# Two gather loops of a graph network: when each pair of gathers may start, by the sums of the slots some supersteps back

## The chip, the cores and the metric

The kernel runs on one core of one Trainium2 chip. The metric is the device time of one execution in microseconds (us); lower is better. A core has TensorE (PE: matmuls, PEld: their weight loads), VectorE (DVE), ScalarE (ACT), GpSimd (POOL) and SyncE (SP), each with its own stream of instructions, and DMA queues that they issue to. They wait for each other by counting semaphores alone.

## The reference, cut to what matters

A graph has 12500 nodes with 64 values each and 200000 edges, sorted by the node they point to (`dst`); `src` is random. Two layers run, each followed by a residual sum and a layer norm over the 64 values.

```python
src = jax.random.randint(..., (200000,), 0, 12500)
dst = (12500 * jax.random.uniform(..., (200000,)) ** 2.0).astype(int32)   # then sorted
# layer 0, u has one row for all nodes
msg = relu(concat([x[dst], x[src], edge_attr, u[dst]]) @ W1 + b1)
agg = segment_sum(msg, dst, 12500)
x = layernorm(x + relu(concat([x, agg, u]) @ W2 + b2))
# layer 1, Z = x @ fc_weight for each of 8 edge types
e = relu(sum(concat([Z[src, type], Z[dst, type]]) * attn[type]))
ex = exp(e - segment_max(e, dst)[dst])
x = layernorm(x + segment_sum(ex / segment_sum(ex, dst)[dst] * Z[src, type], dst))
```

The square in `dst` puts many edges on the first nodes and few on the last.

## The kernel before, in words

**Tiles and slots.** The edges are cut into 1563 **tiles** of 128 edges (`NT`), the nodes into 98 **blocks** of 128 nodes (`NB`). A tile whose edges point into two blocks is worked on twice, once for each block; such a piece of work is a **slot**. There are at most 1563 + 97 slots, padded to 1664 (`NS`). Eight tiles or eight slots are a **superstep** (`O = 8`): 196 supersteps of tiles (`TO`), 208 of slots (`SO`). At first, tile t is slot t; each block border passed adds a slot, so a tile's first slot runs ahead of its number by up to 97. How much is known only on the chip: the phase ahead of the first loop counts it on PE and DVE (`w` plus `pre` is the number of slots before each tile, L769 to L771) and writes tables of registers' values to one partition of `A.tabs`, by way of DRAM (L796 to L804, L536 to L542).

**Gathers.** For each tile, POOL issues one indirect DMA (L453) that fetches 128 rows of 64 (first loop, `Btab`) or 67 floats (second loop, `Ztab`), one per edge, by `src`, into a ring of 184 places (`RING`, 23 supersteps). `gathers` (L435 to L457) is the whole program of POOL in both loops. Its order of waits: at L446, the first loop stops at superstep 10 until the phase ahead has finished with the part of the ring that it borrows (`T["a"]`); from superstep 23 on, at j = 0 (L448), gathers wait until `used` says that superstep s-10 of the slots is through (first loop: `S["full"]`, raised by DVE at L853; second loop: `S["s"]`, raised by PE at L1345); at j = 2, 4, 6 (L451) they wait for the sums of superstep s-11 of the slots up to that j (`S["acc"]`, raised by DVE at each L846 or L1432). After j = 3, L442 waits until the superstep before has landed and counts it for the readers.

**First loop** (`phase_layer0`, L711 and L865, 208 supersteps). PE multiplies one-hot matrices by the block's part of the message (L719) and adds the edge attributes (L724), and raises `m0` and `m1`. DVE makes the one-hots of the next superstep (L830, L834), reduces PE's parts (L873, in two halves), adds the gathered rows (L853, which raises `full` and waits for `landed` by a register, L849), adds per slot (L859), and ACT applies relu (L632). PE multiplies the messages by the one-hot (L732) and raises `s`; DVE adds these products to the block's sum, slot by slot (L846), two supersteps later, one sum between every two of L859.

**Second loop** (`phase_layer1`, L1348 and L1446). In the order of PE: transposes of the scores (L1329, raises `x`), the scores of two supersteps on (L1318, L1323, which read the ring and wait for `landed`, L1320), products with the gathered rows (L1344, two halves that raise `s0` and `s`), and the maxima spread to the edges (L1335) between the halves. On DVE: the scores (L1388), one-hots (L1377 to L1382), then the maxima of a superstep (L1402, which waits for `x`, and L1405 to L1419) woven with the sums of the superstep three before it (L1432, eight per superstep), in this order: L1402 first, then a sum, then a step of the maxima, and so on.

Of the kernel before, what the change touches and what calls it, by code (L numbers as in the profile page):

```python
# [5 lines left out]
F32 = mybir.dt.float32  # L6
BF16 = mybir.dt.bfloat16
I32 = mybir.dt.int32
ALU = mybir.AluOpType
# [4 lines left out]
P = 128  # L14
# [8 lines left out]
O = 8  # L23
TO = -(-NT // O)
# [3 lines left out]
NS = SO * O  # L28
SC = NS // P
RT = 23  # L30
G = 4
WX = 4
PER = P // O
# [400 lines left out]

def gathers(e, A, ring, table, idx, s_g, landed, used, summed, free={}):  # L435

    tiles = lambda s: min(NT - s * O, O)


    def counted(s):  # L440
        e.wait_ge(s_g[s % len(s_g)], 16 * sum(tiles(i) for i in range(s % len(s_g), s + 1, len(s_g))))
        e.sem_inc(landed, 1)  # L442

    for t in range(NT):
        s, j = divmod(t, O)
        if s in free and j == 0:  # L446
            e.wait_ge(*free[s])
        if s >= RT and j == 0:  # L448
            e.wait_ge(used, s - RT + BEHIND + 1)

        if s >= RT and j in (2, 4, 6):  # L451
            e.wait_ge(summed, O * (s - RT + BEHIND - 1) + j)
        e.indirect_dma_start(out=ring[:, place(t), :], out_offset=None, in_=table[:, :],  # L453
                             in_offset=bass.IndirectOffsetOnAxis(ap=idx[:, t:t + 1], axis=0)).then_inc(s_g[s % len(s_g)], 16)
        if s and j == min(3, NT - s * O - 1):
            counted(s - 1)
    counted(TO - 1)  # L457
# [11 lines left out]
def phase_layer0(nc, A):  # L469
# [3 lines left out]
    with ExitStack() as ctx:  # L473
# [20 lines left out]

        rowi = msg[0:SC, :, :, :].rearrange("p a j d -> p (a j d)")[:, 0:3 * P + PER * WX].bitcast(I32)
        rowx = rowi[:, 3 * P:3 * P + PER * WX].rearrange("p (s w) -> p s w", w=WX)
        bf0, bl0, nt, w, nrel, n2, negm, h2, nb128 = (sb("t_" + n, [P, SC], F32) for n in (
            "first last count scan before longer middle half block").split())
# [16 lines left out]
        pR = pM[0:SC, 0, :].rearrange("p (r k) -> p r k", r=4)  # L515
        pR2 = pM[0:SC, 1, 0:2 * P].rearrange("p (r k) -> p r k", r=2)
        pL = [pM[:, 1 + i, :].bitcast(BF16).rearrange("p (m k) -> p m k", k=P) for i in range(2)]
        pY = lambda g: pM[:, 3 if g % 2 == 0 else 0, :].rearrange("p (m k) -> p m k", k=P)
        A3v = A.A3[:, 0:NB, :].rearrange("p (q h) c -> p q h c", h=2)
        names = "oht oh c m0 m1 full pre msg s acc landed".split()  # L520
        S = {n: sem("l0_" + n) for n in names}
# [9 lines left out]
        def _(e):  # L531
# [9 lines left out]
            e.dma_start(wrow[0:1, :, :].rearrange("a (c s) w -> a c (s w)", c=SC), A.rows_d[:, 2 * P:3 * P].unsqueeze(0)).then_inc(T["table"], 16)  # L541
            e.dma_start(xrow[0:1, :, :].rearrange("a (c s) w -> a c (s w)", c=SC), A.rows_d[:, 3 * P:].unsqueeze(0)).then_inc(T["table"], 16)  # L542
            e.wait_ge(T["ix"], 1)
# [3 lines left out]
            e.wait_ge(T["drow"], 16)  # L547
            e.wait_ge(T["table"], 64)

# [23 lines left out]
        @block.gpsimd  # L573
        def _(e):
            gathers(e, A, ring, A.Btab, idx, s_g, S["landed"], S["full"], S["acc"], {XT0 // O: (T["a"], len(CHUNKS))})

# [58 lines left out]
        def _(e):  # L635
# [52 lines left out]
            for r in range(2):  # L688
                last = e.transpose(pR2[:, r, :], rowsf[:, 4 + r, :], A.ident[:, :])
            last.then_inc(T["rowt"], 1)  # L690
            multiplied(2)
# [15 lines left out]
            e.wait_ge(T["parts"], len(CHUNKS))  # L707
            e.wait_ge(T["table"], 64)
            e.wait_ge(T["dl"], 2)
# [26 lines left out]
        def _(e):  # L736
# [33 lines left out]
            done(e.tensor_tensor(out=w[:, :], in0=w[:, :], in1=tot, op=ALU.subtract))  # L770
            done(e.tensor_tensor(out=nrel[:, :], in0=w[:, :], in1=pre, op=ALU.add))  # L771
            done(e.tensor_tensor(out=nrel[:, :], in0=nrel[:, :], in1=A.k128[:, :], op=ALU.subtract))
            done(e.scalar_tensor_tensor(out=negm[:, :], in0=n2[:, :], scalar=-0.5, in1=nrel[:, :], op0=ALU.mult, op1=ALU.subtract))
# [28 lines left out]
            e.tensor_copy(rowx[:, :, 1:2], by(pR2[:, 0, :])[:, :, O - 1:O])  # L802
            e.tensor_copy(rowx[:, :, 2:3], by(pR2[:, 1, :])[:, :, O - 1:O])
            e.memset(rowx[:, :, 3:4], 0).then_inc(T["rowi"], 1)  # L804
            remainder(0)
# [17 lines left out]
            e.wait_ge(T["dl"], 2)  # L823
            e.wait_ge(T["table"], 64)
            e.tensor_copy(iota, A.iota[:, 0:P]).then_inc(s_io, 1)
# [401 lines left out]
def phase_layer1(nc, A):  # L1227

    QO, QT, QV = 7, 5, 4
    with ExitStack() as ctx:  # L1230
# [30 lines left out]
        pB = [pair[1][:, 512 - 3 * O:512].rearrange("p (j c) -> p j c", c=3) for pair in p_s]  # L1261
        names = "oht e ev ohe x m3 b ed ohx s0 s acc dve act ex ty landed".split()
        S = {n: sem("l1_" + n) for n in names}
# [10 lines left out]
        @block.gpsimd  # L1274
        def _(e):
            gathers(e, A, ring, A.Ztab, idx, s_g, S["landed"], S["s"], S["acc"])

# [302 lines left out]
def build(nc, A):  # L1580
    with ExitStack() as ctx:
# [35 lines left out]
        A.idx0 = sb("idx0", [P, NTP], I32)  # L1617
        A.s_typ = ctx.enter_context(nc.semaphore("typ_loaded"))

        A.s_xc = [ctx.enter_context(nc.semaphore(f"x_chunk{i}")) for i in range(len(CHUNKS))]  # L1620
# [81 lines left out]
```

## Time and profile before

| | |
|---|---|
| Time, median of 3 runs | 5584.88 us (5583.66 to 5586.26) |
| Profiled execution: its time, its span | 5585.71 us, 5584.0 us |
| Busy, of the span | PE 55%, PEld 50%, DVE 53%, ACT 23%, POOL 54% |
| Granted TensorE clock, mean | 0.519 of full speed |
| Gathers | 1563 in each loop, 947 ns (median) each |
| First loop, first to last L853 | 182.4 to 2849.4 us |
| Second loop, first to last L1402 | 3053.0 to 5528.6 us |

No engine is busy for much more than half of the time, so the shares say little; the loops have to be read superstep by superstep. The busy time of POOL is that of the gathers' issue alone, not of their transfers. "Remote" as a releaser means that the signal's sender isn't seen in the profile at that time; "issue" that nothing the profile shows was waited for.

### The profile page before, as it was taken

The page shows a single profiled execution, that of the slowest core. Times are in us where ns is not written, and L with a number is a line of the kernel's source. Part 1 is how long each engine was busy: PE and PEld are TensorE (multiplying, and loading weights), DVE is VectorE, ACT ScalarE, POOL GpSimd, SP SyncE. Part 2 cuts the span into 40 slices and gives each one's busy share as a digit, 9 for nine tenths or more (in the row PEclk, how much of TensorE's full clock was granted, in tenths as well). Part 3 has the DMA queues.
Part 4 walks back from the last instruction along what each step waited for, and adds up shares of the span by engine and source line. Part 5 has one row for each costly group of instructions (what it writes and reads, how often), then busy time and mean ns, then how long its engine had stood idle before and what let it go on. Part 6 is the DMA issues. An engine that isn't in the chain of part 4 may idle for free. (4 is left out here: it accounts for less than half of the span.)

```text
span 5584.0 us, 71029 instructions
## 1 busy us (share of the span) xinstructions
PE 3080.6 (55%) x17849; PEld 2768.8 (50%) x17849; DVE 2980.1 (53%) x9486; ACT 1278.0 (23%) x4180; POOL 3034.1 (54%) x3265
## 2 busy tenths in 40 slices
PE   2265555455555555545784066555555656655576
PEld 1264444444444444444772055555555555555565
DVE  1265554455555555555773065555555555555567
ACT  0100000000000000000022044444444444444455
POOL 5525555555555555555215706666666666666631
PEclk5555555555555555555566555555555555555555
DMA  3211111111111111111125101111111111111111
GB/s 115 82 45 51 46 53 53 45 51 46 54 52 45 52 46 53 52 44 52 53 100 181 28 27 46 47 47 47 47 47 47 47 47 47 47 47 47 47 38 32
DMA packets 172540, 300.15 MB, mean 54 GB/s; under 512 B 71719, under 2 KB 78235, under 8 KB 158844
## 3 DMA queue, kind: packets, MB, share of 16 engines
q0 software_dynamic: 100032, 105.03, 9.8%
q1 hardware_dynamic: 70662, 188.25, 9.4%
q8 instruction: 173, 2.83, 0.2%
q10 hardware_dynamic: 1462, 2.30, 0.1%
q14 instruction: 211, 1.73, 0.1%
HBM read 260.36 MB, written 34.99 MB: 53 GB/s over the span
## 5 line engine op out<-in xcount | busy, mean ns | idle before, releaser
L453 POOL DMA_INDIRECT ring<-Btab,idx x1563 | 1486.5, 951 | 1214.7 <-DVE XA L846 610.3
L453 POOL DMA_INDIRECT ring<-Ztab,idx x1563 | 1479.9, 947 | 922.2 <-issue 400.0
L719 PE MATMUL p_m<-A,oht 128*128 x1664 | 438.3, 365 | 1061.8 <-DVE full L853 1023.5
L1344 PE MATMUL p_s<-ring,ohx 128*128 x3328 | 808.9, 420 | 191.2 <-issue 187.2
L732 PE MATMUL p_s<-msg,oh 128*128 128x64 f32 x3328 | 763.8, 418 | 178.2 <-issue 137.0
L1344 PEld LDWEIGHTS p_s<-ring,ohx 128*128 128x128 f32 x3328 | 738.8, 325 | 214.4 <-issue 214.1
L732 PEld LDWEIGHTS p_s<-msg,oh 128*128 128x128 f32 x3328 | 731.0, 329 | 204.8 <-issue 204.5
L873 DVE TENSOR_REDUCE p_t<-p_m 128x256 f32<-128x768 f32 x416 | 380.0, 958 | 817.4 <-remote 809.6
L719 PEld LDWEIGHTS p_m<-A,oht 128*128 128x128 bf16 x1664 | 237.6, 145 | 1153.8 <-issue 1109.8
L1402 DVE TENSOR_REDUCE mslot<-p_x 128x8 f32<-128x1024 f32 x208 | 254.7, 1225 | 896.8 <-remote 882.6
L632 ACT ACTIVATE msg<-p_t 128x512 f32<-128x512 f32 x208 | 124.2, 597 | 2552.7 <-issue 2161.9
L724 PE MATMUL p_m<-W1c,eaT 65*128 65x128 f32 x1664 | 572.6, 448 | 0.0
L1293 ACT ACTIVATE ohe<-oh,ev 128x128 f32<-128x128 bf16 x1664 | 505.2, 386 | 163.0 <-issue 104.1
L1432 DVE SCALAR_TENSOR_TENSOR XA<-XA,ff,p_s 128x65 f32 x1664 | 467.8, 281 | 130.4 <-issue 59.6
L1287 ACT ACTIVATE ohx<-oh,ex 128x128 f32<-128x128 bf16 x1664 | 508.9, 388 | 0.0
L724 PEld LDWEIGHTS p_m<-W1c,eaT 65*128 65x128 f32 x1664 | 455.8, 334 | 7.2 <-issue 0.4
L1318 PE MATMUL p_e<-S,oht 128*128 x1664 | 207.9, 189 | 399.3 <-issue 368.4
L830 DVE TENSOR_TENSOR oh<-p_i,dstl 128x1024 f32<-128x1024 f32 x208 | 253.2, 1217 | 314.9 <-remote 255.3
L1329 PE MATMUL p_x<-ident,ohe 128*128 128x128 f32 x1664 | 398.2, 418 | 1.8 <-issue 1.8
L859 DVE TENSOR_TENSOR p_t<-p_t,full 128x64 f32<-128x64 f32 x1664 | 386.0, 233 | 13.3 <-issue 7.5
L846 DVE TENSOR_TENSOR XA<-XA,p_s 128x64 f32 x1664 | 366.6, 220 | 37.6 <-issue 9.7
L1323 PE MATMUL p_e<-ring,ident_h 128*128 x1664 | 212.2, 185 | 285.5 <-issue 281.6
(211 smaller groups left out, 2716.4 us busy)
## 6 DMA issues: line engine op xcount, KB each, us to landing
drow<-drow_d SPq DMA_DIRECT2D x104, 1024.0 KB
eaT<-in_eaT_in SPq DMA_DIRECT2D x208, 128.0 KB
Ztab<-Z_stage SPq DMA_DIRECT2D x49, 536.0 KB, 5.1
ring<-Btab,idx POOLq DMA_INDIRECT x1563
ring<-Ztab,idx POOLq DMA_INDIRECT x1563
xTB<-in_xTB_in SPq DMA_DIRECT2D x7, 448.0 KB, 4.0
Btab<-B_stage SPq DMA_DIRECT2D x7, 448.0 KB, 6.0
ring<-in_xTA_in SPq DMA_DIRECT2D x7, 448.0 KB, 4.2
```

Of the source, the lines that this page charges most:

```text
L453: e.indirect_dma_start(out=ring[:, place(t), :], out_offset=None, in_=table[:, :], in_offset=bass.IndirectOffsetOnAxis(ap=idx[:, t:t + 1], ...
L719: e.matmul(parts(j), OHT[:, s % 2, j, :], A.A3[:, bass.ds(b, 1), :].rearrange("p a c -> p (a c)"), start=True, stop=True)
L724: last = e.matmul(own(j // 2), eaT[:, s % QE, j // 2, :], A.W1c2[:, :], start=True, stop=True)
L732: last = e.matmul(pS[r % 2][:, j, :], OH[:, r % QO, j, :], msg[:, r % 2, j, :], start=True, stop=True)
L846: e.tensor_tensor(out=acc, in0=acc, in1=pS[s % 2][:, j:j + 1, :], op=ALU.add).then_inc(S["acc"], 1)
L859: ins = e.tensor_tensor(out=pT[:, j:j + 1, :], in0=pT[:, j:j + 1, :], in1=full[:, bass.ds(t, 1), :], op=ALU.add)
L873: e.tensor_reduce(out=pT[:, h * H:(h + 1) * H, :], in_=half(h), axis=AXX, op=ALU.add).then_inc(T["dve"], 1)
L1287: ins = e.activation(OHx[:, o, j, :], OH[:, s % QO, j, :], ACT.Copy, scale=ex[:, o, j:j + 1])
L1293: ins = e.activation(OHe[:, s % 2, j, :], OH[:, s % QO, j, :], ACT.Relu, scale=ev[:, s % QV, j:j + 1])
L1329: last = e.transpose(pX[:, j, :], OHe[:, s % 2, j, :], A.ident[:, :])
L1344: last = e.matmul(pS[s % 2][h][:, j % 4, :], OHx[:, s % 2, j, :], ring[:, bass.ds(t, 1), 0:D + 1], start=True, stop=True)
L1432: e.scalar_tensor_tensor(out=acc, in0=acc, scalar=ff[:, s % QV, j:j + 1], in1=pS[s % 2][j // 4][:, j % 4:j % 4 + 1, :], op0=ALU.mult, op1= ...
```

## The change

A third row of `A.tabs` gets, for each superstep of tiles, its first slot (`vrow`), by one more transpose on PE, one more copy on DVE and one more small DMA of SP; SP, PE and DVE wait for a count of 80 in place of 64 for it. In `gathers`, the waits for sums at j = 2, 4, 6 by constants go. In their place every gather with an even j from superstep 10 on waits until the sum of slot `vrow[s - lead] + j` is done, with `lead` 7 in the first loop and 10 in the second. The value comes from registers, which POOL loads for eight supersteps at a time, and each such wait raises a semaphore `near`. The wait for `used` stays. In the first loop a further stop is added at superstep 7, until the first `full`.

```diff
-def gathers(e, A, ring, table, idx, s_g, landed, used, summed, free={}):
-
+def gathers(e, A, ring, table, idx, s_g, landed, used, summed, near, name, lead, first, free={}):
+
+    regs = [e.alloc_register(f"{name}{i}") for i in range(O)]
     tiles = lambda s: min(NT - s * O, O)
...
         if s >= RT and j == 0:
             e.wait_ge(used, s - RT + BEHIND + 1)
 
-        if s >= RT and j in (2, 4, 6):
-            e.wait_ge(summed, O * (s - RT + BEHIND - 1) + j)
+        if s >= first and j % 2 == 0:
+            i = (s - first) % O
+            if i == 0 and j == 0:
+                n = min(O, TO - s)
+                e.reg_load(regs[0:n], A.vrow[0:1, s - lead:s - lead + n])
+            e.wait_ge(summed, e.snap(regs[i], min_val=0, max_val=NS) + (j + 1)).then_inc(near, 1)
         e.indirect_dma_start(out=ring[:, place(t), :], out_offset=None, in_=table[:, :],
...
-            e.dma_start(xrow[0:1, :, :].rearrange("a (c s) w -> a c (s w)", c=SC), A.rows_d[:, 3 * P:].unsqueeze(0)).then_inc(T["table"], 16)
+            e.dma_start(xrow[0:1, :, :].rearrange("a (c s) w -> a c (s w)", c=SC), A.rows_d[:, 3 * P:3 * P + PER * WX].unsqueeze(0)).then_inc(T["table"], 16)
+            e.dma_start(A.vrow.rearrange("a (c s) -> a c s", c=SC), A.rows_d[:, 3 * P + PER * WX:].unsqueeze(0)).then_inc(T["table"], 16)
...
-            e.wait_ge(T["table"], 64)
+            e.wait_ge(T["table"], 80)
...
-            gathers(e, A, ring, A.Btab, idx, s_g, S["landed"], S["full"], S["acc"], {XT0 // O: (T["a"], len(CHUNKS))})
+            gathers(e, A, ring, A.Btab, idx, s_g, S["landed"], S["full"], S["acc"], S["near"], "l0pg", 7, 10, {7: (S["full"], 1), XT0 // O: (T["a"], len(CHUNKS))})
...
             for r in range(2):
-                last = e.transpose(pR2[:, r, :], rowsf[:, 4 + r, :], A.ident[:, :])
-            last.then_inc(T["rowt"], 1)
+                e.transpose(pR2[:, r, :], rowsf[:, 4 + r, :], A.ident[:, :])
+            e.transpose(pR2[:, 2, :], tbef[:, :], A.ident[:, :]).then_inc(T["rowt"], 1)
...
-            done(e.tensor_tensor(out=nrel[:, :], in0=w[:, :], in1=pre, op=ALU.add))
-            done(e.tensor_tensor(out=nrel[:, :], in0=nrel[:, :], in1=A.k128[:, :], op=ALU.subtract))
+            done(e.tensor_tensor(out=tbef[:, :], in0=w[:, :], in1=pre, op=ALU.add))
+            done(e.tensor_tensor(out=nrel[:, :], in0=tbef[:, :], in1=A.k128[:, :], op=ALU.subtract))
...
+            e.tensor_copy(rowi[:, 3 * P + PER * WX:].unsqueeze(2), by(pR2[:, 2, :])[:, :, 0:1])
...
-            gathers(e, A, ring, A.Ztab, idx, s_g, S["landed"], S["s"], S["acc"])
+            gathers(e, A, ring, A.Ztab, idx, s_g, S["landed"], S["s"], S["acc"], S["near"], "l1pg", 10, 10)
...
+        A.vrow = A.tabs[96:97, 0:SC * PER]
```

## Rows read from the trace of the kernel before

**Rows 1.** One line's instructions: L853 and L1402, once per superstep, by stretch (duration ns, first to last start).

```profile
L853 DVE TENSOR_TENSOR full<-p_m,ring x14: 677/690/692, 182.4 to 389.2; 128x512 f32 x14
...
L853 DVE TENSOR_TENSOR full<-p_m,ring x173: 677/691/693, 396.1 to 2701.8; 128x512 f32 x173
...
L853 DVE TENSOR_TENSOR full<-p_m,ring x21: 677/691/692, 2708.7 to 2849.4; 128x512 f32 x21
...
L1402 DVE TENSOR_REDUCE mslot<-p_x x13: 1215/1224/1226, 3256.9 to 3348.6; 128x8 f32<-128x1024 f32 x13
...
L1402 DVE TENSOR_REDUCE mslot<-p_x x174: 1223/1225/1227, 3356.0 to 5394.0; 128x8 f32<-128x1024 f32 x174
...
  remote: 777.1, 172
...
L1402 DVE TENSOR_REDUCE mslot<-p_x x18: 1216/1224/1226, 5401.7 to 5528.6; 128x8 f32<-128x1024 f32 x18
```

**Rows 2.** The same view of the gathers, L453, by stretch.

```profile
L453 POOL DMA_INDIRECT ring<-Btab,idx x80: 943/947/2037, 31.5 to 132.2; - x80
...
L453 POOL DMA_INDIRECT ring<-Ztab,idx x184: 943/947/1196, 2997.5 to 3227.0; - x184
...
L453 POOL DMA_INDIRECT ring<-Ztab,idx x1379: 942/947/1070, 3354.5 to 5389.3; - x197
```

**Rows 3.** Timeline of POOL, first loop (start us, us, engine, line; idle before, releaser).

```profile
1496.77 0.94 POOL L453 DMA_INDIRECT ring<-Btab,idx  x1 [6.90 <-DVE XA L846]
...
1515.52 0.94 POOL L453 DMA_INDIRECT ring<-Btab,idx  x1 [0.30 <-issue]
1523.50 0.94 POOL L453 DMA_INDIRECT ring<-Btab,idx  x1 [7.04 <-DVE XA L846]
```

**Rows 4.** Timeline of DVE, first loop.

```profile
1519.48 1.83 DVE L873 TENSOR_REDUCE p_t<-p_m 128x256 f32<-128x768 f32 x2 [4.76 <-remote]
...
1522.60 0.21 DVE L846 TENSOR_TENSOR XA<-XA,p_s 128x64 f32 x1
...
1523.01 0.22 DVE L846 TENSOR_TENSOR XA<-XA,p_s 128x64 f32 x1
...
1527.16 1.82 DVE L873 TENSOR_REDUCE p_t<-p_m 128x256 f32<-128x768 f32 x2
1528.89 0.68 DVE L853 TENSOR_TENSOR full<-p_m,ring 128x512 f32 x1
```

**Rows 5.** Timeline of POOL, second loop.

```profile
4004.48 0.95 POOL L453 DMA_INDIRECT ring<-Ztab,idx  x1 [2.10 <-remote]
...
4013.24 0.94 POOL L453 DMA_INDIRECT ring<-Ztab,idx  x1 [0.30 <-issue]
4016.34 0.94 POOL L453 DMA_INDIRECT ring<-Ztab,idx  x1 [2.16 <-remote]
```

**Rows 6.** Timeline of DVE, second loop.

```profile
4016.20 1.23 DVE L1402 TENSOR_REDUCE mslot<-p_x 128x8 f32<-128x1024 f32 x1 [4.59 <-remote]
4017.34 0.27 DVE L1432 SCALAR_TENSOR_TENSOR XA<-XA,ff,p_s 128x65 f32 x1
...
4017.77 0.28 DVE L1432 SCALAR_TENSOR_TENSOR XA<-XA,ff,p_s 128x65 f32 x1
```

**Rows 7.** Timeline of PE, second loop.

```profile
4007.98 1.95 PE L1344 MATMUL p_s<-ring,ohx 128*128 x8
4009.73 1.91 PE L1329 MATMUL p_x<-ident,ohe 128*128 128x128 f32 x8
...
4015.89 0.18 PE L1318 MATMUL p_e<-S,oht 128*128 x1 [1.25 <-issue]
```

**Rows 8.** Timeline of DVE after the streak that opens the second loop.

```profile
3254.62 0.36 DVE L1388 TENSOR_TENSOR prod<-p_e,ty 128x192 f32<-128x192 f32 x1 [21.08 <-remote]
```

**Rows 9.** Busy time in two stretches (us; busy us and count per engine; TensorE clock, DMA).

```profile
310.00:390.00 80.00, 75.22 (x352) 69.33 (x350) 74.50 (x230) 6.57 (x11) 0.00 (x0) 0.50 0.13 45
390.00:2704.00 2314.00, 1209.27 (x5544) 1101.86 (x5544) 1198.19 (x3641) 103.31 (x173) 1309.95 (x1379) 0.50 0.18 50
```

More of the change, by code:

```diff
@@ L493, in phase_layer0 @@
         rowsf = sb("rows_f", [P, 6, SC], F32)
-        rowi = msg[0:SC, :, :, :].rearrange("p a j d -> p (a j d)")[:, 0:3 * P + PER * WX].bitcast(I32)
+        rowi = msg[0:SC, :, :, :].rearrange("p a j d -> p (a j d)")[:, 0:3 * P + PER * WX + PER].bitcast(I32)
         rowx = rowi[:, 3 * P:3 * P + PER * WX].rearrange("p (s w) -> p s w", w=WX)
+        tbef = sb("t_slot", [P, SC], F32)
         bf0, bl0, nt, w, nrel, n2, negm, h2, nb128 = (sb("t_" + n, [P, SC], F32) for n in (
@@ L515, in phase_layer0 @@
         pR = pM[0:SC, 0, :].rearrange("p (r k) -> p r k", r=4)
-        pR2 = pM[0:SC, 1, 0:2 * P].rearrange("p (r k) -> p r k", r=2)
+        pR2 = pM[0:SC, 1, 0:3 * P].rearrange("p (r k) -> p r k", r=3)
         pL = [pM[:, 1 + i, :].bitcast(BF16).rearrange("p (m k) -> p m k", k=P) for i in range(2)]
@@ L519, in phase_layer0 @@
         A3v = A.A3[:, 0:NB, :].rearrange("p (q h) c -> p q h c", h=2)
-        names = "oht oh c m0 m1 full pre msg s acc landed".split()
+        names = "oht oh c m0 m1 full pre msg s acc landed near".split()
         S = {n: sem("l0_" + n) for n in names}
@@ L707, in _ @@
             e.wait_ge(T["parts"], len(CHUNKS))
-            e.wait_ge(T["table"], 64)
+            e.wait_ge(T["table"], 80)
             e.wait_ge(T["dl"], 2)
@@ L823, in _ @@
             e.wait_ge(T["dl"], 2)
-            e.wait_ge(T["table"], 64)
+            e.wait_ge(T["table"], 80)
             e.tensor_copy(iota, A.iota[:, 0:P]).then_inc(s_io, 1)
@@ L1261, in phase_layer1 @@
         pB = [pair[1][:, 512 - 3 * O:512].rearrange("p (j c) -> p j c", c=3) for pair in p_s]
-        names = "oht e ev ohe x m3 b ed ohx s0 s acc dve act ex ty landed".split()
+        names = "oht e ev ohe x m3 b ed ohx s0 s acc dve act ex ty landed near".split()
         S = {n: sem("l1_" + n) for n in names}
@@ L1692 @@
     A.drow_d = dr("drow_d", (NS, P), BF16)
-    A.rows_d = dr("rows_d", (SC, 3 * P + PER * WX), I32)
+    A.rows_d = dr("rows_d", (SC, 3 * P + PER * WX + PER), I32)
     A.ix1_d = dr("ix1_d", (P, NTP), I32)
```

## Prediction

> **What bounds the kernel now.** I first read the stretches of busy time, to compare supersteps beside gathers with supersteps without them; then the counts of one instruction per superstep; then both loops instruction by instruction on POOL, DVE and PE.
>
> A superstep of the first loop takes (2849.4 - 2708.7) / 20 = 7.0 us while POOL issues nothing, and (2701.8 - 396.1) / 172 = 13.4 us beside gathers; a superstep of the second takes (3348.6 - 3256.9) / 12 = 7.6 us without and (5394.0 - 3356.0) / 173 = 11.8 us with [rows 1]. So the gathers set the time, yet POOL is not full: a gather starts every (1515.52 - 1496.77) / 15 = 1.25 us, eight take 10 us, and 1379 of the second loop's 1563 (as many of the first's) are issued beside supersteps [rows 2, 3]. The rest is idle time of POOL with a fixed pattern.
>
> **First loop** [rows 3, 4]: POOL issues 16 gathers without a break (1496.77 to 1516.46) and then idles 7.04 us, until a sum of DVE (L846) opens the next wait. DVE passes one superstep beside such a streak (L853 at 1528.89 beside the streak from 1523.50) and then stands still, "remote" (4.76 us before the L873 of 1519.48 alone). L873 goes on at 1519.48, 3.02 us after the last gather's end; 3.75 us later the second sum is done, and 0.27 us later POOL starts. Period: 3.02 + 3.75 + 0.27 + 19.69 = 26.73 us for two supersteps.
>
> **Second loop** [rows 5, 6, 7]: a streak has 8 gathers. PE issues the transposes for the maxima (L1329) by 4011.64, but DVE's L1402, which needs them, starts at 4016.20, 2.02 us after the streak's end (4014.18); so in 172 of 174 supersteps, "remote" [rows 1]. PE itself crawls at the end, 1.25 us before one small matmul. So while gathers stream, PE's signals come out late, and in a bunch shortly after the streak. The rows show this, not its cause. POOL starts at 4016.34, with PE's signal and ahead of every sum: L448 to L452 let gathers 0 and 1 of a superstep go by the count of `S["s"]`, which PE raises, and the waits at j = 2, 4, 6 ask for sums a superstep older. Period 0.14 + 9.70 + 2.02 = 11.86 us.
>
> **The change, part by part.** *How many gathers run where.* Now each loop has superstep s of the tiles wait for superstep s-10 of the slots; the tiles run out 22 supersteps of slots before the end, and 11 + 21 supersteps of the first loop (the 14 up to 389.2 less three beside the second streak, and the last 21) and 13 + 18 of the second pass without gathers [rows 1]. After the change gathers follow the slot of their tile to the end. There are 1660 slots for 1563 tiles, so a superstep of slots brings 1483 / 196 = 7.57 gathers (1483 tiles from superstep 10 on; the 185th superstep of tiles starts near slot 1567, an estimate from the destinations' square law, so 196 supersteps of sums have gathers behind them).
>
> *First loop, ahead of it.* 56 gathers run ahead of the stop for the first `full`, instead of 80. PE and DVE's sorting stands behind that streak, which took (133.2 - 31.5) / 80 = 1.27 us each [rows 2]: 24 x 1.27 = 30 us earlier, so the first L853 comes at 182.4 - 30 = 152. Then 24 gathers stream (30 us, and 4 us until PE's signals are back), and supersteps pass at 7.0 us until the third one's sums, near 211 us.
>
> *First loop, steady.* The wait that opens a streak is still one on L846: the first sum instead of the second for even first slots (0.41 us sooner), the second for odd ones. Two supersteps still fit into a streak, as the second one's sums fall 7 us after the first's. Period 3.02 + 3.54 + 0.27 + 19.69 = 26.5 us for 16, and 25.4 us for 15.1 gathers; 98 of them are 2490 us. Then 6 supersteps of 7.0 us and one restart of 3 us: the last L853 at 211 + 2490 + 45 = 2746, against 2849.4 [rows 1]. **First loop and what is ahead of it: -103 us.**
>
> *Second loop, start.* 80 gathers stream instead of 184: 2997.5 + 100 = 3097.7. After a streak of 8, 16 and 184 the signals are back after 2.0, 3.0 and 26.7 us (the last from 3227.95 to 3254.62) [rows 2 to 6, 8]: about 1 us + 0.14 us per gather, 12 us for 80. L1402 goes on at 3110, the third from there is at 3126, and the first sum at 3127.5 starts the steady stretch (now: 3354.5).
>
> *Second loop, steady.* Here the wait changes its nature. Gather 0 now waits for the **sum** of the first slot of the tile superstep ten back, which stands behind L1402 on DVE. From L1402's start the first sum is done after 1.41 us, the second after 1.85 [rows 6]; with the 0.27 us of the first loop POOL starts at 1.68 or 2.12, mean 1.90 us, where it now starts at 0.14. Does the next L1402 still stand behind the streak? Its signal rides on the last L1329, whose issue ends 7.2 us after POOL's start now, and 5.0 to 5.4 us after it then. In the first loop signals pass early in a streak: DVE's two L873 from 1527.16 on follow theirs without a gap, 4.6 us after POOL's start at most [rows 3, 4]. In the second, the `S["s"]` of the L1344 that ends at 4009.93, 5.4 us after POOL's start, is stuck: POOL has it only at 4016.34 [rows 5, 7]. I take "stuck", by the row of the same loop at the same distance. Period 1.90 + 7.57 x 1.25 - 0.30 + 1.96 = 13.0 us; 196 are 2548 us. Then 8 supersteps of 7.5 us. Last L1402: 3127.5 + 2548 + 60 = 5736, against 5528.6 [rows 1]. **Second loop: +207 us.** What is queued behind POOL's wait are only further gathers; who waits for them (L849, L1320) needs them about five supersteps later, so none starves.
>
> *Small parts.* The added wait by register, its increment and a load of eight registers per eight supersteps are issued while POOL's queue still holds gathers: waits already stand in front of every second gather, and the gap stays 0.30 us [rows 5]. I take 0; the upper end is one further 0.30 us per pair where that cover is gone, 2 x 742 x 0.30 = 445 us, and it would show as gaps of 0.6. The extra transpose, copy and small transfer ahead of the first loop stand behind the streak: 0, at most 3 us, one restart.
>
> *A rule against the trace.* DVE's work per superstep is 74.5 / 11 = 6.77 us without gathers and 1198 / 173 = 6.93 us beside them [rows 9]; the 6.3 us between the two superstep times are waiting. The Trainium skill, "GPSIMD Engine Reference", Key points, says that GpSimd shares its SBUF interfaces with VectorE, with contention beside instructions in a 2-port mode or with two SBUF inputs. By that alone a gather would cost the same wherever it runs, and the sum would be near 0 in place of +104 us. The trace leaves it 0.16 of the 6.3 us.
>
> **Sum.** -103 + 207 = +104 us on the profiled execution (5585.7 us, span 5584.0), which is 0.8 us above the median of the runs: 5689, or **5688 us** against 5584.88.
>
> **Rivals.** 1. *The second loop keeps its rhythm* (ends faster): L1402 is released early enough that POOL's idle time stays 2.1 us. Period 11.86 - 0.54 = 11.3 us, last L1402 at 3127.5 + 2215 + 60 = 5403, so -126, with the first loop -229: 5356. For it: all of the room at both ends of the loops is then won. Against: the sums come after L1402, and L1402 came after the streak in nearly all supersteps [rows 1]. Chance 0.13.
>
> 2. *The second loop falls into the first loop's pairs* (faster): as POOL starts 1.8 us later, PE's L1329 slips out before the signals stick, DVE sums once more beside the streak, and it grows to 15 gathers. Period per two supersteps 1.90 + 18.6 + 2.9 = 23.4 us, 98 of them 2293: -48, together -151: 5434. It decides at one point, whether signals still pass 5.0 to 5.4 us into a streak. Chance 0.14.
>
> 3. *Half way* (within 0.2% or a little faster): signals trickle out while gathers stream (one matmul after 1.25 us at the end of a streak, [rows 7]), and L1402 comes before the streak's end plus 2 us. Period 12.2 to 12.5: 5530 to 5590. Chance 0.09.
>
> 4. *The first loop loses its pairs* (much slower): POOL's start 0.4 us sooner makes PE's second signal (m1) stick, and each superstep pays the 6.8 us of idle time alone: 196 x 16.0 = 3140 instead of 2490: 6340. Against: even a late signal only has to come before the streak ends. Chance 0.03.
>
> 5. *Nothing moves*: a gather costs what it adds to DVE's instructions beside it (6.93 against 6.77 us per superstep) and its own 1.25 us of POOL, so the same 1563 gathers cost the same wherever they run: 5570 to 5590. Against: the waiting is 40 times that. Chance 0.04.
>
> **Numbers.** The forecast has 0.57. Its own range is 5600 to 5770: periods of 12.6 to 13.4 us in the second loop, 60 to 140 us from the first. For 8 in 10 the range reaches down over rivals 3 and 2: 5420 to 5770; rival 1, rival 4 and the extra gap stay outside. A difference within 0.2% (11 us) can't be told from no change here. Slower: 0.57 + 0.03 and some of rival 3 = 0.62; same: 0.06; faster: 0.13 + 0.14 and the rest of 3 = 0.32.
>
> **What would show it.** Right: POOL's first gather of a superstep in the second loop comes 1.7 to 2.1 us after L1402's start and behind an L1432, POOL idles 3.7 us there, L1402 recurs every 13 us, and no stretch of 15 supersteps without gathers is left; the first loop ends near 2750 us. Wrong: streaks of 15 in the second loop, L1402 every 11 to 12 us, gaps of 0.6 us between gathers, or streaks of 8 in the first loop.

## The result, and the profile after

| | before | after |
|---|---|---|
| Time, median (lowest to highest) | 5584.77 us (5583.66 to 5586.26) | 5698.13 us (5685.48 to 5702.73), 4 runs each |
| Ratio | | 1.0199, 95% interval 1.0186 to 1.0211 |
| Profiled execution: time, span | 5585.71, 5584.0 us | 5696.78, 5695.1 us |

The change makes the kernel slower by 113 us, or 2.0%; 5688 us was forecast. In the new kernel the gathers are L458, the first loop's `full` L861 (L853 before), its sums L854 (L846), its reduces L881 (L873), the second loop's transposes L1337 (L1329), maxima L1410 (L1402) and sums L1440 (L1432).

One line's instructions by stretch, after (duration in ns, first to last start); they answer [rows 1, 2]:

```profile
L861 DVE TENSOR_TENSOR full<-p_m,ring x6: 681/692/693, 148.1 to 207.1; 128x512 f32 x6
...
L861 DVE TENSOR_TENSOR full<-p_m,ring x195: 675/691/693, 214.0 to 2742.7; 128x512 f32 x195
...
L861 DVE TENSOR_TENSOR full<-p_m,ring x7: 681/685/692, 2749.6 to 2795.4; 128x512 f32 x7
...
L1410 DVE TENSOR_REDUCE mslot<-p_x x195: 1204/1225/1226, 3069.8 to 5557.5; 128x8 f32<-128x1024 f32 x195
...
  remote: 699.1, 142
...
L1410 DVE TENSOR_REDUCE mslot<-p_x x10: 1224/1225/1226, 5564.8 to 5639.4; 128x8 f32<-128x1024 f32 x10
...
L458 POOL DMA_INDIRECT ring<-Btab,idx x56: 943/947/2030, 31.2 to 101.9; - x56
...
L458 POOL DMA_INDIRECT ring<-Btab,idx x24: 942/947/948, 149.1 to 177.9; - x24
...
L458 POOL DMA_INDIRECT ring<-Ztab,idx x80: 943/947/1164, 2944.5 to 3043.6; - x80
```

A **streak** is here a row of gathers with no gap above 0.6 us between them, twice the usual gap of 0.30. Both long stretches without gathers are gone: the first loop's supersteps beside gathers are 195 now, the second's 195, and only 7 and 10 pass without. The first loop ends 54 us earlier (2795.4 against 2849.4), the second takes 165 us longer: its end moves by 5639.4 - 5528.6 = 111 us in spite of the 54. A superstep of the second loop beside gathers takes (5557.5 - 3069.8) / 194 = 12.82 us, against 11.8 before [rows 1].

The timeline of POOL, after, where a streak opens (start us, us, engine, line; idle before, releaser), first loop, then second:

```profile
263.12 0.95 POOL L458 DMA_INDIRECT ring<-Btab,idx  x1 [6.86 <-DVE XA L854]
265.92 0.97 POOL L458 DMA_INDIRECT ring<-Btab,idx  x1 [1.86 <-DVE XA L854]
...
1507.35 0.95 POOL L458 DMA_INDIRECT ring<-Btab,idx  x1 [6.91 <-DVE XA L854]
...
1535.20 0.95 POOL L458 DMA_INDIRECT ring<-Btab,idx  x1 [8.15 <-DVE XA L854]
...
1559.41 0.94 POOL L458 DMA_INDIRECT ring<-Btab,idx  x1 [7.00 <-DVE XA L854]
...
4020.59 0.94 POOL L458 DMA_INDIRECT ring<-Ztab,idx  x1 [3.88 <-DVE XA L1440]
...
4034.13 0.95 POOL L458 DMA_INDIRECT ring<-Ztab,idx  x1 [3.84 <-DVE XA L1440]
...
4045.27 0.95 POOL L458 DMA_INDIRECT ring<-Ztab,idx  x1 [1.44 <-DVE XA L1440]
...
4061.86 0.94 POOL L458 DMA_INDIRECT ring<-Ztab,idx  x1 [6.90 <-DVE XA L1440]
```

The timeline of DVE, after, second loop:

```profile
4018.39 1.23 DVE L1410 TENSOR_REDUCE mslot<-p_x 128x8 f32<-128x1024 f32 x1 [6.36 <-remote]
...
4019.53 0.27 DVE L1440 SCALAR_TENSOR_TENSOR XA<-XA,ff,p_s 128x65 f32 x1
...
4031.93 1.22 DVE L1410 TENSOR_REDUCE mslot<-p_x 128x8 f32<-128x1024 f32 x1 [6.25 <-remote]
...
4042.61 1.23 DVE L1410 TENSOR_REDUCE mslot<-p_x 128x8 f32<-128x1024 f32 x1 [3.36 <-remote]
```

And of PE, after, in the same two supersteps:

```profile
4023.78 1.91 PE L1337 MATMUL p_x<-ident,ohe 128*128 128x128 f32 x8
...
4037.31 1.91 PE L1337 MATMUL p_x<-ident,ohe 128*128 128x128 f32 x8
```

The new wait is where it was expected: a streak of the second loop opens on a sum (L1440), 4020.59 - 4018.39 = 2.20 us after the maxima, where it opened 0.14 us after them [rows 5, 6]. Two things are not as expected. The first sum ends at 4019.53 + 0.27 = 4019.80, so POOL starts 0.79 us after it, not 0.27. And the next maxima don't always wait for the streak's end: the transposes end 5.1 us into both streaks (4025.69 and 4039.22), yet the maxima follow 11.34 us into the one (4031.93) and 8.48 us into the other (4042.61).

### The profile page after: what moved, and what is told of

Same layout as the page of the kernel before. It is cut to its first block and busy times, and to the rows that moved or that the text cites. A ratio compares the mean times of both kernels' runs of the same rounds, so it can differ in the third digit from the quotient of the medians.

```text
span 5695.1 us, 74049 instructions
## 1 busy us (share of the span) xinstructions
PE 3152.9 (55%) x17850; PEld 2799.8 (49%) x17850; DVE 2982.9 (52%) x9487; ACT 1282.4 (23%) x4180; POOL 3031.5 (53%) x3265
## 5 line engine op out<-in xcount | busy, mean ns | idle before, releaser
L458 POOL DMA_INDIRECT ring<-Btab,idx x1563 | 1485.1, 950 | 1267.6 <-DVE XA L854 789.0
L458 POOL DMA_INDIRECT ring<-Ztab,idx x1563 | 1480.8, 947 | 1160.9 <-DVE XA L1440 774.3
L1410 DVE TENSOR_REDUCE mslot<-p_x 128x8 f32<-128x1024 f32 x208 | 254.5, 1224 | 790.3 <-remote 733.8
L881 DVE TENSOR_REDUCE p_t<-p_m 128x256 f32<-128x768 f32 x416 | 380.2, 957 | 468.7 <-remote 466.9
L1440 DVE SCALAR_TENSOR_TENSOR XA<-XA,ff,p_s 128x65 f32 x1664 | 468.3, 281 | 128.9 <-DVE XA L1440 66.0
L1337 PE MATMUL p_x<-ident,ohe 128*128 128x128 f32 x1664 | 415.8, 417 | 94.7 <-issue 89.7
L1343 PE MATMUL p_s<-m,oht 128*128 128x3 bf16 x1664 | 79.0, 169 | 606.1 <-DVE m L1427 552.1
L1337 PEld LDWEIGHTS p_x<-ident,ohe 128*128 128x128 f32 x1664 | 351.1, 235 | 116.7 <-issue 116.7
L1343 PEld LDWEIGHTS p_s<-m,oht 128*128 128x128 bf16 x1664 | 72.7, 111 | 640.1 <-DVE m L1427 582.3
```

Source lines behind the costliest of these rows:

```text
L881: e.tensor_reduce(out=pT[:, h * H:(h + 1) * H, :], in_=half(h), axis=AXX, op=ALU.add).then_inc(T["dve"], 1)
L1337: last = e.transpose(pX[:, j, :], OHe[:, s % 2, j, :], A.ident[:, :])
L1410: step(e.tensor_reduce(out=ms[:, :], in_=pX[:, :, :], axis=AXX, op=ALU.max))
L1440: e.scalar_tensor_tensor(out=acc, in0=acc, scalar=ff[:, s % QV, j:j + 1], in1=pS[s % 2][j // 4][:, j % 4:j % 4 + 1, :], op0=ALU.mult, op1= ...
```

## The experiments

All of them have one register operation more between three loads and the waits that use the value (the larger of the value and a lower bound: `held` in the diffs); the two made from the kernel before, before_apart and before_pause, have it at two loads, those of DVE and PE. They ran in three sets: `control` to `before_apart`, `pe_gate_second` to `pe_gate_first`, and the rest. The kernel before took 5584.3 us in the first set, 5635.8 and 5634.4 us in the others, so kernels of different sets are compared by their ratios to it, or by traces of one set. The ratio is the rougher of the two: with the same code as in control, a superstep of the second loop takes 12.72 us in control and 13.12 in pe_gate_first, so a kernel with the table in both loops lost more between the sets than the 51 us of the kernel before. No control ran in the later sets.

**1. control.** The changed kernel with that operation.

```diff
-                e.wait_ge(S["landed"], e.snap(xreg[0], min_val=1, max_val=TO))
+                e.wait_ge(S["landed"], held(e, xreg[0], 1, TO))
```

> The changed kernel, with one register operation (the larger of the value and its lower bound) between a load and the wait that uses it: 208 times each on DVE and PE, and inside POOL's fused register operations. Every experiment has them. Theory: they stand behind waits, 5698 us as the changed kernel, within 10. Rival: on DVE and PE they cost 0.04 us on the path per superstep, 416 x 0.04 = 17 us, 5715.

Measured: 5702.74 us, 1.0218 (1.0201 to 1.0235). The operation costs nothing that can be told.

**2. first_only, and 3. second_only.** The table in one loop, the old waits in the other.

```diff
-        if s >= first and j % 2 == 0:
+        if name == "l1pg":
+            if s >= RT and j in (2, 4, 6):
+                e.wait_ge(summed, O * (s - RT + BEHIND - 1) + j)
+        elif s >= first and j % 2 == 0:
```

In `second_only` the name is "l0pg", and the stop at superstep 7 goes.

> The first loop waits by the table, the second keeps the waits of before. Theory (the two loops' parts are independent, and the changed kernel's trace gives their sizes): the first loop and what is ahead of it give 54 us back, the second loop is as before: 5585 - 54 = 5531, within 10; the maxima of the second loop recur every 11.8 us beside gathers. Rival (the second loop is slow because of something else that the change brought, such as the longer rows of the tables or the moved start): 5650 or more.

> The second loop waits by the table, the first keeps the waits of before, with its 80 gathers ahead. Theory (independent parts): 5585 + 165 = 5750, within 15, and POOL idles 2.4 to 3.9 us before a streak of 8 in the second loop. Rival (part of the loss is the earlier end of the first loop): below 5720.

Measured: first_only 5539.24 us, 0.9919 (0.9903 to 0.9936); second_only 5760.57 us, 1.0313 (1.0295 to 1.0331). That is -45 and +176 us, +131 together against +118 in the control: the parts add up within 13 us, and the change to the first loop alone beats the kernel before by 0.8%. The maxima (L1413 in both), first_only:

```profile
L1413 DVE TENSOR_REDUCE mslot<-p_x x171: 1224/1225/1227, 3329.8 to 5338.5; 128x8 f32<-128x1024 f32 x171
```

and second_only:

```profile
L1413 DVE TENSOR_REDUCE mslot<-p_x x193: 1204/1225/1226, 3144.3 to 5604.4; 128x8 f32<-128x1024 f32 x193
```

2008.7 / 170 = 11.82 us per superstep with the old waits, 2460.1 / 192 = 12.81 us with the table.

**4. before_apart.** The kernel before, its waits for sums as instructions of their own.

```diff
-            e.wait_ge(summed, O * (s - RT + BEHIND - 1) + j)
+            e.wait_ge(summed, O * (s - RT + BEHIND - 1) + j).then_inc(near, 1)
```

> The kernel before, but the waits at j = 2, 4, 6 stand as instructions of their own ahead of the gather (each raises a semaphore that nobody reads), as the changed kernel's waits do; the numbers waited for are the old ones. Theory: POOL needs 0.75 us from such a wait's end to the gather's start where a wait in the gather itself needs 0.27, which shows where the wait opens a streak: first loop 85 streaks x 0.48 = +41 us, POOL idle 7.5 us per streak; second loop 0, as its streaks open at j = 0: 5626. Rival (the step of the prediction: hidden): 5585 to 5590, idle time 7.0. Second rival: the separate instruction costs 0.3 us at each of the 1100 pairs: +300 and gaps of 0.6.

Measured: 5634.61 us, 1.0091 (1.0074 to 1.0108): +50 us for a wait on the same numbers. POOL's timeline, before_apart, first loop:

```profile
1517.48 0.94 POOL L453 DMA_INDIRECT ring<-Btab,idx  x1 [7.70 <-DVE XA L846]
...
1544.77 0.94 POOL L453 DMA_INDIRECT ring<-Btab,idx  x1 [7.62 <-DVE XA L846]
```

DVE's, before_apart, the second sum of the superstep, which opens the first of these streaks:

```profile
1516.47 0.22 DVE L846 TENSOR_TENSOR XA<-XA,p_s 128x64 f32 x1
```

It ends at 1516.69, and POOL starts 0.79 us later; in the kernel before that was 0.27 us [rows 3, 4]. So it is for all of the 87 gathers that such a wait opens: 0.78 to 0.79 us here, 0.27 us in the kernel before. No gap within a streak grows (0.305 us on average in both). So a wait that stands ahead of the gather costs 0.51 us more than one in the gather, exactly where it ends POOL's idle time: 87 x 0.51 = 44 us, and the last `full` comes 44.5 us later (2893.9 against 2849.4). The idle time itself grew by 0.57 us (7.61 against 7.04); the remaining 0.06 us is not the wait's. The Trainium skill, "Perfetto Trace Analysis", DMA Instruction — SWDGE (GPSIMD), has an order of steps that fits: a gather's own semaphore wait comes after the sequencer has decoded and pushed it. A wait ahead of it would leave those steps for afterwards. No run shows the steps themselves; that section of the Trainium skill gives no price, these runs do.

**5. pe_gate_second.** Another event opens the second loop's streaks; the table stays.

```diff
-        if s >= first and j % 2 == 0:
+        if s >= first and j % 2 == 0 and (j == 0 or name != "l1pg"):
...
-            e.wait_ge(summed, held(e, regs[i], 0, NS) + (j + 1)).then_inc(near, 1)
+            if name == "l1pg":
+                e.wait_ge(used, held(e, regs[i], 0, NS, 3) + 1).then_inc(near, 1)
+            else:
+                e.wait_ge(summed, held(e, regs[i], 0, NS) + (j + 1)).then_inc(near, 1)
```

The 3 is a shift to the right; `used` is `S["s"]` here.

> The changed kernel, but in the second loop the first gather of a superstep of tiles waits for PE's signal S[s] of the superstep of slots in which its tile lies (first slot divided by 8), and the other gathers for nothing. The distance stays the changed kernel's; only the event that opens a streak is another. Theory (the loss is the 2 us from PE's signal to DVE's sum): POOL starts 0.14 + 0.5 = 0.64 us after the maxima instead of 2.2; period 0.64 + 9.70 + 1.8 to 2.0 = 12.1 to 12.3 us for 185 streaks, and 11 supersteps without a streak at 7.6: 2340 us, 130 less than the changed kernel: 5570, within 25. Rival (the loss comes from following the slots, whatever the event): 5690 to 5715.

Measured: 5713.66 us, 1.0142 (1.0125 to 1.0159). Neither number came: the ratio lies below the control's, by a third of what was expected. By the trace it is more. In this set, experiment 8 has the changed kernel's second loop untouched. The maxima of both, first pe_gate_second:

```profile
L1413 DVE TENSOR_REDUCE mslot<-p_x x192: 1205/1225/1226, 3147.1 to 5552.1; 128x8 f32<-128x1024 f32 x192
```

then pe_gate_first:

```profile
L1413 DVE TENSOR_REDUCE mslot<-p_x x192: 1205/1225/1226, 2882.3 to 5388.5; 128x8 f32<-128x1024 f32 x192
```

2405.0 / 191 = 12.59 against 2506.2 / 191 = 13.12 us per superstep: 0.53 x 196 = 104 us less, of the 130 expected. The event is thus a good part of the loss, but the old rhythm of 11.8 us doesn't come back: besides 117 streaks of 8 there are 20 of 16, with 8.3 us of idle time behind them on average. The edit also drops three of a superstep's four waits; before_apart shows that such waits cost nothing within a streak, but no run changes the event alone.

**6. later_sums.** Three sums later in the second loop.

```diff
-            e.wait_ge(summed, held(e, regs[i], 0, NS) + (j + 1)).then_inc(near, 1)
+            e.wait_ge(summed, held(e, regs[i], 0, NS) + (j + (4 if name == "l1pg" else 1))).then_inc(near, 1)
```

> The changed kernel, but in the second loop each wait asks for three sums more, so that POOL starts 3 x 0.44 + 0.15 = 1.5 us later in a superstep. Theory (signals stick from about 5 us into a streak on): the transposes end 3.6 us into the streak instead of 5.1, their signal passes at once, and the next maxima come beside the same streak: streaks of 14 to 16, 25 to 26.5 us for two supersteps, 5690 to 5780. Rival (each superstep is as late as its wait): streaks of 8, period 12.6 + 1.5 = 14.1, 5703 + 185 x 1.5 = 5980.

Measured: 5787.85 us, 1.0272 (1.0251 to 1.0292), 13.02 us per superstep beside the 13.12 of the same set. The experiment failed in its aim: POOL still started 2.4 us after the maxima. As every second gather has a wait, whichever of them falls on a superstep's first or second sum opens the streak, so three sums more only move the boundary between streaks to other gathers. Experiment 11 does it properly.

**7. pause.** A fill of 1.40 us after the sixth gather of a superstep in the second loop.

```diff
+        if rest is not None and s >= first and j == 5:
+            if s > first:
+                e.wait_ge(rest[1], s - first)
+            e.memset(rest[0][:, :], 0.0).then_inc(rest[1], 1)
```

> The changed kernel, but in the second loop POOL fills an unused tile of 128 x 1536 after the sixth gather of each superstep, which takes it some 1.5 us (an estimate; the trace tells). Theory (PE's signals are held only while gathers follow each other without a break): the signal of the transposes comes out in the pause, the maxima start 8 to 9 us after POOL's start instead of 11.4, the sum for the next streak is there as this one ends, and POOL idles under 1 us: period 12.0 us, 5703 - 0.6 x 196 = 5585, within 50, although POOL does 280 us more. Rival (PE is slowed by the work of the gathers themselves, pause or no pause): period 12.6 + 1.5 = 14.1, 5980.

Measured: 5703.55 us, 1.0122 (1.0102 to 1.0142), 12.60 us per superstep: less than without the fills, though POOL does 185 x 1.40 us more. The rival is out, but the test isn't clean, for the reason just given: the sixth gather of a superstep of tiles lies at changing places in a streak. Experiment 9 repeats it where it does not.

**8. pe_gate_first.** The edit of experiment 5 for the first loop, on `S["m1"]`:

```diff
+            if name == "l0pg":
+                e.wait_ge(m1, held(e, regs[i], 0, NS, 3) + 3).then_inc(near, 1)
```

> The changed kernel, but in the first loop the first gather of a superstep of tiles waits for PE's signal S[m1] two supersteps behind its slot's superstep (the event ahead of the two reduces of the superstep in which the changed kernel's sum falls), and the other gathers for nothing. Theory: POOL starts with PE's signal, the next one then comes over 5 us into the streak and sticks: streaks of 8, period 0.64 + 9.70 + 2.2 = 12.5 us for 185 streaks and 11 supersteps at 7.0: 2390 us against 2540, so 5703 - 150 = 5550, within 40. Rival (the fourth of the prediction: pairs are lost and each superstep pays the long idle time): 16 us per superstep, 6250.

Measured: 5522.56 us, 0.9798 (0.9782 to 0.9815). The first loop's `full` (L864), pe_gate_first:

```profile
L864 DVE TENSOR_TENSOR full<-p_m,ring x195: 679/692/693, 219.2 to 2514.7; 128x512 f32 x195
```

2295.5 / 194 = 11.83 us per superstep, against 13.30 with the table in the same set (later_sums), 13.03 after and 13.4 before; 155 streaks of 8 with a mean period of 12.47 us, as worked out (12.5). The last `full` comes at 2564.9 us, 284 us ahead of that in later_sums. The pairs are lost, but for 14 streaks of 15 that each follow a single gather and the gap of a register load, and it is faster: the long idle time belongs to a streak that waits for DVE, not to single supersteps. Here too the event and the number of waits changed together.

**9. before_pause.** The fill (128 x 1920) in the second loop of the kernel before, where each streak opens at the first gather.

```diff
+        if rest is not None and s >= RT and j == 5:
+            if s > RT:
+                e.wait_ge(rest[1], s - RT)
+            e.memset(rest[0][:, :], 0.0).then_inc(rest[1], 1)
```

> The kernel before, but in the second loop POOL fills an unused tile of 128 x 1920 after the sixth gather of each superstep; there a streak opens at the first gather, so the pause lies 7.2 us into it, and takes 1.75 us by the 1.40 us of 1536 elements. Theory (PE's signals are held while gathers follow each other without a break): the transposes' signal comes out about 9 us after POOL's start instead of 11.7, the next streak's signal too, POOL's idle time of 2.1 us between streaks falls to 0.3, and the period is about 11.8 as before: 5585, within 25, although POOL does 172 x 1.75 = 301 us more; the first loop is unchanged. Rival (PE is slow because of the gathers themselves, pause or not): period 13.5, 5585 + 301 = 5886.

Measured: 5646.09 us, 1.0019 (1.0009 to 1.0029), for 172 fills of 1.72 us = 296 us of added work. POOL's timeline, before_pause:

```profile
4001.16 0.94 POOL L453 DMA_INDIRECT ring<-Ztab,idx  x1 [1.11 <-remote]
...
4008.35 1.72 POOL L458 MEMSET rest<- 128x1920 f32 x1
4010.23 0.95 POOL L453 DMA_INDIRECT ring<-Ztab,idx  x1 [0.17 <-issue]
...
4012.74 0.95 POOL L453 DMA_INDIRECT ring<-Ztab,idx  x1 [0.30 <-issue]
...
4019.93 1.72 POOL L458 MEMSET rest<- 128x1920 f32 x1
...
4025.16 0.95 POOL L453 DMA_INDIRECT ring<-Ztab,idx  x1 [1.14 <-remote]
```

DVE's, before_pause (L1407 are the maxima), and PE's transposes for the last two of them:

```profile
4001.02 1.23 DVE L1407 TENSOR_REDUCE mslot<-p_x 128x8 f32<-128x1024 f32 x1 [7.25 <-remote]
...
4010.27 1.21 DVE L1407 TENSOR_REDUCE mslot<-p_x 128x8 f32<-128x1024 f32 x1
...
4025.02 1.23 DVE L1407 TENSOR_REDUCE mslot<-p_x 128x8 f32<-128x1024 f32 x1 [7.33 <-remote]
...
4006.40 1.91 PE L1334 MATMUL p_x<-ident,ohe 128*128 128x128 f32 x8
...
4015.78 1.91 PE L1334 MATMUL p_x<-ident,ohe 128*128 128x128 f32 x8
```

In the first of the two supersteps the transposes end as the fill starts (4008.31), and the maxima come 9.1 us after POOL's start (before: 11.7), 1.9 us after its sixth gather and 0.04 us after its seventh has started; POOL goes on into the next superstep without a wait (4012.74). In the second the fill follows eight gathers in a row (4010.23 to 4019.93) and doesn't suffice: the transposes end at 4017.69, and the maxima come 7.3 us later. POOL idles 1.1 us per two supersteps instead of 4.2. So the signals are held by the unbroken row of gathers, not by the gathers' amount: a pause that costs POOL 296 us costs the kernel 12.

**10. mixed, and 12. mixed_pause.** The first loop of experiment 8 with the second loop's old waits (the edit of experiment 2); then the fill of 128 x 1536 in its second loop.

> The first loop as in pe_gate_first, the second with the waits of before: both parts that were faster by themselves. Theory (the loops' parts are independent): 0.9798 x 0.9919 / 1.0218 = 0.951 of the time before, 5311 us where that is 5584, within 25. Rival (a first loop that ends early only moves the wait): 0.98.

> The kernel mixed, and in the second loop POOL fills an unused tile of 128 x 1536 (1.40 us) after the sixth gather of each superstep. Theory (signals held while gathers stream): the signals come out in the pause or 0.4 us after it, so period 11.5 to 11.9 us instead of 11.8: within 50 us of mixed. Rival (no release by a pause): mixed + 172 x 1.4 = 241 us.

Measured: mixed 5330.09 us, 0.9466 (0.9450 to 0.9482), 5.3% under the kernel before; mixed_pause 5337.21 us, 0.9475 (0.9459 to 0.9491): 7 us more for fills of 172 x 1.40 = 241 us. The gates of mixed, `full` and maxima:

```profile
L864 DVE TENSOR_TENSOR full<-p_m,ring x193: 681/692/693, 220.2 to 2494.4; 128x512 f32 x193
...
L1413 DVE TENSOR_REDUCE mslot<-p_x x174: 1224/1225/1226, 3079.1 to 5138.3; 128x8 f32<-128x1024 f32 x174
```

11.84 and 11.90 us per superstep: both loops now have streaks of 8 that open on a signal of PE.

The time of mixed_pause is the theory's, but its mechanism is not. One superstep of mixed_pause, POOL's timeline, then PE's transposes and DVE's maxima:

```profile
4013.64 1.40 POOL L466 MEMSET rest<- 128x1536 f32 x1
...
4018.47 0.94 POOL L461 DMA_INDIRECT ring<-Ztab,idx  x1 [1.08 <-remote]
...
4011.71 1.91 PE L1345 MATMUL p_x<-ident,ohe 128*128 128x128 f32 x8
...
4018.33 1.23 DVE L1418 TENSOR_REDUCE mslot<-p_x 128x8 f32<-128x1024 f32 x1 [3.02 <-remote]
```

The transposes end as the fill starts (4013.62), as in before_pause, but the maxima come 4.7 us later, 3.3 us after the fill's end; in none of the 172 supersteps do they come within 0.6 us of it. The break between gathers is 1.56 us here; the break of 1.88 us in before_pause sufficed behind six gathers. The fill is paid for in another way: only two gathers follow it, behind them the signal takes 0.9 us instead of some 2, and POOL idles 1.07 us between streaks instead of 2.23.

**11. fifth_sum.** In the second loop the first gather waits for the fifth sum of its superstep of slots, the others for nothing.

```diff
-        if s >= first and j % 2 == 0:
+        if s >= first and j % 2 == 0 and (j == 0 or name != "l1pg"):
...
+            if name == "l1pg":
+                e.wait_ge(summed, held(e, regs[i], 0, NS, -O) + 5).then_inc(near, 1)
```

The -O clears the lowest three bits of the slot's number.

> The changed kernel, but in the second loop the first gather of a superstep of tiles waits for the fifth sum of the superstep of slots in which its tile lies, and the others for nothing: unlike in later_sums, every streak now opens at the same sum. Theory (signals stick only from about 5 us into a streak on): POOL starts 4.0 us after the maxima, the transposes end 3.3 us into the streak, their signal passes, a second superstep runs beside the same streak: streaks of 16, 26.5 to 27 us for two supersteps, 13.4 per superstep: ratio to before 1.03 to 1.05. Rival (signals are held from a streak's start on): streaks of 8, 4.0 + 9.7 + 1.7 = 15.4 us per superstep: 1.10 to 1.12.

Measured: 5981.97 us, 1.0607 (1.0587 to 1.0626), between the two. DVE's timeline, fifth_sum, beside the streak from 4132.28 (L1413 are the maxima):

```profile
4128.22 1.23 DVE L1413 TENSOR_REDUCE mslot<-p_x 128x8 f32<-128x1024 f32 x1 [7.65 <-remote]
...
4135.55 1.23 DVE L1413 TENSOR_REDUCE mslot<-p_x 128x8 f32<-128x1024 f32 x1
...
4157.40 1.22 DVE L1413 TENSOR_REDUCE mslot<-p_x 128x8 f32<-128x1024 f32 x1
```

PE's:

```profile
4133.60 1.91 PE L1340 MATMUL p_x<-ident,ohe 128*128 128x128 f32 x8
```

The transposes end at 4135.51, 3.2 us into the streak, and the maxima start 0.04 us later, though gathers stream: the signal passes, the streak grows to 16 (55 do; 61 stay at 8), and the next maxima come 21.85 us later. With the streaks of other runs this gives the point at which signals stick. From the traces of three kernels, the time from the end of the transposes to the maxima, in the second loop's steady stretch, for transposes that end within a streak:

| Transposes end, after POOL's start | kernel, cases | delay, median (range) |
|---|---|---|
| under 2.5 us | after, 9 | 0.04 us (0.04 to 0.25) |
| 3.2 to 3.7 us | fifth_sum, 57 | 0.04 us (0.04 to 1.43) |
| 4.0 to 4.5 us | after, 5 | 4.4 us (1.5 to 4.6) |
| 4.0 to 4.5 us | fifth_sum, 9 | 4.1 us (2.4 to 6.3) |
| 4.5 to 4.8 us | after, 38 | 3.2 us (1.0 to 5.3) |
| 4.5 to 4.8 us | fifth_sum, 43 | 5.4 us (2.6 to 7.0) |
| 4.8 to 5.3 us | after, 70 | 5.2 us (3.4 to 6.6) |
| 5.3 to 8 us | after, 33 | 5.3 us (2.7 to 8.0) |
| 6 to 8 us | before, 171 | 4.5 us (4.0 to 4.6) |

## Why the prediction came out

*What bounds.* Right. before_pause shows what the rows only suggested: PE's signals wait for a break in the row of gathers, and 1.88 us of it suffice behind six gathers. mixed_pause shows that 1.56 us don't.

*Ahead of the first loop.* -30 us were forecast for 24 gathers fewer; the first `full` comes at 148.1 instead of 182.4, -34. The steady stretch starts at 208.7 (211).

*First loop, steady.* The pairs stayed, as forecast. A period of 25.4 us was forecast; two supersteps take 2 x (2742.7 - 214.0) / 194 = 26.07. The step that failed is in the small parts: "I take 0" for the wait by register, as POOL's queue covers it. It does, but not for the gather that opens a streak: there POOL starts 0.79 us after the sum and not 0.27. before_apart prices that at 0.51 us a streak, 98 x 0.51 = 50 us; the first loop missed its forecast by 2795.4 - 2746 = 49 us. A smaller cost of the same part: the load of eight registers leaves a gap of 1.86 us where it falls just behind an opening gather, 14 times in all, 6 of them in the first loop, 14 x 1.56 = 22 us at most, counted at 0 too (the 265.92 of POOL's timeline above). That the one cost matches the miss so closely is partly chance: the end of the loop (8 us more) and a start 2 us earlier lie in the 49 us too. The added transpose, copy and transfer cost nothing that shows. The gaps of 0.6 us at every pair, the prediction's upper end, didn't come.

*Second loop, start.* From the loop's first gather to the steady stretch 130 us were forecast (2997.5 to 3127.5); it took 3072.0 - 2944.5 = 127.5.

*Second loop, steady.* +207 us were forecast for the loop, it was +165; the period 12.82 us instead of 13.0. Two terms were off, against each other. POOL starts 2.20 or 2.65 us after the maxima instead of 1.68 or 2.12, the same half microsecond as in the first loop. And "stuck" was the right choice, but too hard: behind the 129 streaks of 8 the maxima come 1.2 us after the streak's end on average, not 1.96, because the signal often comes out before. The half microsecond itself has the transposes fall that much earlier in the streak: they mostly end 5.1 or 4.65 us into it, nearer to the point between 3.5 and 4 us under which signals pass. The prediction took "stuck" for 5.0 to 5.4 us, from one row of this loop, and left open what holds below; by experiment 11's table signals are delayed from 4.0 us on, if not always to the streak's end. So some of rival 3 is in the result, and a little of rival 2 (17 streaks of 13 to 15).

*The rule against the trace.* Busy time after, one stretch of the first loop (stretch and its length, then busy us and count of PE, PEld, DVE, ACT and POOL, TensorE's granted clock, DMA share, GB/s):

```profile
214.00:2742.70 2528.70, 1364.34 (x6214) 1244.24 (x6213) 1341.50 (x4075) 115.86 (x194) 1394.76 (x1470) 0.50 0.18 50
```

DVE's own work is 1341.50 / 194 = 6.92 us per superstep, as before beside gathers (6.93), while the superstep went from 13.4 to 13.03 us: what moved was waiting. By the rule of the Trainium skill's "GPSIMD Engine Reference" alone nothing would have. (The prediction's 6.3 us between the two superstep times is 13.4 - 7.0 = 6.4.)

*The sum.* -54 + 165 = +111 on the profiled execution instead of -103 + 207 = +104. The total fits this closely by luck: 49 us too little in the one loop stand against 42 us too much in the other. The direction and the mechanism, a second loop that opens behind DVE's sums and so idles longer, are what the prediction had right. Its range of 5600 to 5770 follows from the second loop's periods with the first loop at -103; with the stated 60 to 140 us from the first as well it would have been 5574 to 5810.

*The rivals.* Rival 1 (the rhythm stays) fell with the sums behind the maxima; pe_gate_second gave back 0.53 us of the superstep by another event. Rival 4 took it that a first loop without pairs must be much slower; pe_gate_first has hardly any and takes 11.83 us. Rival 5 (a gather costs the same wherever it runs) is refuted by before_pause and mixed: the same 1563 gathers, 5.3% less time.

*Open.* What holds PE's signals while gathers follow each other isn't shown by any run, only when they are held; no run separates POOL's issuing of the gathers from the transfers that it starts. A gather that carries the wait by register in itself, which might save the half microsecond, wasn't tried. Why pe_gate_second still makes streaks of 16 wasn't followed up. Nor was the length of break that releases a signal, beyond the two lengths tried.

## What to carry to other kernels

When an engine's stream of work delays another engine's signals, ask first which event opens the stream. Here that was worth more than moving work under it: the first loop gained 54 us by the gathers that the change moved, and 284 us more when its streaks opened on PE's signal, by one wait per superstep, and not on sums that DVE computes behind it. Short breaks in the stream cost the kernel far less than they cost the engine (12 us for 296, 7 for 241), but they were no gain where the streaks opened on PE's signal already; where they opened on the sums (pause), the superstep went from 13.12 to 12.60 us. A wait that ends an engine's idle time has a price of its own, here 0.5 us if it stands ahead of the instruction instead of in it; cost it there, even where it is hidden everywhere else. And look which of many waits opens the streak before moving a number in it: here it was whichever fell on the first sum.

## What the hardware showed that was not expected

The signals' delay has a sharp edge: up to 3.5 us into a row of gathers the signal of PE's transposes in the second loop passes in 0.04 us, as a rule, and from 4.0 to 5.3 us into it each of the 165 signals in the table was held, for 1.0 to 7.0 us; the few between 3.5 and 3.7 us took up to 1.4 us. A break in the row has an edge of its own: behind six gathers 1.88 us let the signal out (before_pause), 1.56 us didn't (mixed_pause).

The delay isn't the same in every set of runs. The first loop's code is the same in control, pe_gate_second, later_sums, pause and fifth_sum, but the last `full` came at 2805.1 us in the first set and at 2847.2 to 2852.5 in the others, with 7.76 against 8.30 us of idle time behind a streak of 16; the kernel before took 5584 and 5635 us.

A kernel can do 296 us more work on one engine and be only 12 us slower: much of the work stands where the engine would otherwise wait (before_pause).
